# One masked comparison in place of two in the position step of a GNN kernel's edge sort

### What is the reference?

```python
x = _layernorm(x + _L0_gnn_ref(x, src, dst, edge_weight, ...), axis=-1)
x = _layernorm(x + _L1_gnn_ref(x, src, dst, ...), axis=-1)       # two GIN layers
x = _layernorm(x + _L2_gnn_ref(x, edge_index, edge_attr_128, ...), axis=-1)
x = _layernorm(x + _L3_gnn_ref(x, edge_index_t, ...), axis=-1)
# each of them sums over edges by node, for example in L0, called with (src, dst):
feat_neigh = jax.ops.segment_sum(edge_val[:, None] * feat_in[edge_col], edge_row, num_segments=n)
```

### Which lines change?

Counting used up to two instructions for a column: one comparison over the earlier columns of the batch, with its sum in `before`, and one masked comparison over the own column, with its sum in `later`; an addition for each group of ten joined the two. Now one masked comparison covers the earlier columns and the own one, 128 to 640 elements wide, with its sum in `later`. The mask `earlier` becomes 640 wide: ones, and the triangle in its last 128 columns. A column that stands at place jj of its batch reads the last (jj + 1) x 128 columns of it. The tile `before`, its memset with the wait ahead of it, and the addition are gone.

```diff
-        before = take((2, SG))
-        earlier = take((P,), BF16)
+        earlier = take((CG * P,), BF16)
...
-            pool.affine_select(out=earlier[:, :], in_=earlier[:, :], compare_op=ALU.is_gt, fill=0.0, base=0,
+            pool.affine_select(out=earlier[:, (CG - 1) * P:CG * P], in_=earlier[:, (CG - 1) * P:CG * P], compare_op=ALU.is_gt, fill=0.0, base=0,
                                pattern=[[-1, P]], channel_multiplier=1).then_inc(s_const, 1)
...
-            dve.wait_ge(o.stored, 32)
-            ch(dve.memset(before, 0.0))
-
...
                 for j in range(n):
                     c, jj = q * SG + j, j % CG
-                    if jj:
-                        dve.tensor_scalar(unread(q, j)[:, 0:jj * P].rearrange("p (j e) -> p j e", e=P), row_bc[:, q % 4, j - jj:j, 0:P], cell_f[:, c:c + 1], 0.0,
-                                          ALU.is_equal, ALU.add, accum_out=before[:, q % 2, j:j + 1])
-                    dve.scalar_tensor_tensor(out=unread(q, j)[:, jj * P:(jj + 1) * P], in0=row_bc[:, q % 4, j, 0:P], scalar=cell_f[:, c:c + 1],
-                                             in1=earlier[:, :], op0=ALU.is_equal, op1=ALU.mult, accum_out=later[:, q % 2, j:j + 1])
+                    w = (jj + 1) * P
+                    dve.scalar_tensor_tensor(out=unread(q, j).rearrange("p (j e) -> p j e", e=P), in0=row_bc[:, q % 4, j - jj:j + 1, 0:P], scalar=cell_f[:, c:c + 1],
+                                             in1=earlier[:, (CG - 1 - jj) * P:CG * P].rearrange("p (j e) -> p j e", e=P),
+                                             op0=ALU.is_equal, op1=ALU.mult, accum_out=later[:, q % 2, j:j + 1])
...
-                ch(dve.tensor_tensor(later[:, q % 2, 0:n], later[:, q % 2, 0:n], before[:, q % 2, 0:n], ALU.add))
```

### Where does the old version spend its time?

How to read it: one execution, slowest core, us unless ns; L and a number is a source line. 1 busy time by engine, 2 the same in 40 slices (tenths; PEclk the granted TensorE clock), 3 DMA queues, 4 the chain that set the end, 5 groups by cost and what they waited for, 6 DMA issues and landing times.

```text
span 13334.4 us, 242061 instructions
## 1 busy us (share of the span) xinstructions
PE 7825.9 (59%) x49340; PEld 5918.8 (44%) x49341; DVE 10078.8 (76%) x42759; ACT 2938.1 (22%) x9903; POOL 6752.9 (51%) x7116
## 2 busy tenths in 40 slices
PE   5000000344444489999899999788888874444442
PEld 4000000343333355555555555488888863444442
DVE  8888887454444489999889999778888875566566
ACT  1000000000000043333333333356666640000000
POOL 2777777777777700000000000077777747777774
PEclk5555555555555589999999999899999985555555
DMA  4545555913111223333223333344444553333333
GB/s 119 177 153 154 157 158 156 68 51 52 52 52 52 65 77 83 83 83 83 66 74 84 84 84 84 99 129 130 131 130 131 130 136 80 80 80 80 80 80 86
DMA packets 1553069, 1311.87 MB, mean 98 GB/s; under 512 B 420058, under 2 KB 1415933, under 8 KB 1552285
## 3 DMA queue, kind: packets, MB, share of 16 engines
q1 hardware_dynamic: 1095700, 715.85, 21.8%
q0 software_dynamic: 224352, 469.74, 13.2%
q10 hardware_dynamic: 232626, 122.48, 3.5%
HBM read 1133.89 MB, written 173.47 MB: 98 GB/s over the span
## 4 chain that ended last, share of the span: by engine, by line
POOL 25%; DVE 21%; issue 13%; DVEq 3%; PE 2%; DMA 1%; ACT 1%; SPq 0%; ACTq 0%; POOLq 0%
POOL work L894 25%; DVE work L2029 14%; DVE work L2026 3%; DVE big L2039 2%; DVEq L2013 1%; DVEq L167 1%; DVE work L2022 0%; PE ps L1450 0%; DVE work L1972 0%; DVE work L1966 0%; PE ps L1470 0%; DMA x_tab<-work 0%; PE ps L1437 0%; DVEq L2039 0%; DVEq L2024 0%
## 5 line engine op out<-in xcount | busy, mean ns | idle before, releaser
L894 POOL DMA_INDIRECT work<-q_tab,pay_a x1760 | 1672.4, 950 | 2495.9 <-DVE big L1781 1960.1
L2029 DVE TENSOR_SCALAR work<-work 128x512 bf16<-128x512 f16 x9024 | 2564.6, 349 | 1.0 <-PE ps L1392 1.0
L1778 DVE TENSOR_TENSOR big<-big,ps 128x128 f32 (+1 forms) x5280 | 1499.8, 284 | 1322.9 <-PE ps L1267 930.5
L1392 PE MATMUL ps<-work 128*96 128x512 bf16 x9024 | 2392.7, 388 | 3.9
L894 POOL DMA_INDIRECT work<-h_tab,pay_a x1760 | 1671.0, 949 | 668.8 <-issue 535.9
L894 POOL DMA_INDIRECT work<-in_x_dram,pay_a x1760 | 1694.0, 963 | 545.1 <-issue 534.9
L861 POOL DMA_INDIRECT edges_a<-work,big x1660 | 1607.2, 968 | 557.5 <-issue 510.0
L1267 PE MATMUL ps<-work 128*128 128x128 f32 x3520 | 901.9, 438 | 1453.8 <-DMA work<-in_x_dram,pay_a 847.4
L1043 ACT ACTIVATE work<-ps 128x384 bf16<-128x384 f32 x2256 | 1105.8, 490 | 2428.5 <-PE ps L1383 2428.5
L1542 PE MATMUL ps<-work 128*128 128x129 f32 x3520 | 917.1, 442 | 1218.8 <-DVE work L1770 1218.8
L1267 PEld LDWEIGHTS ps<-work 128*128 128x128 f32 x3520 | 778.9, 326 | 1565.8 <-issue 1490.3
(11 more groups left out here) (380 smaller groups left out, 13799.6 us busy)
## 6 DMA issues: line engine op xcount, KB each, us to landing
work<-pair_lo SPq DMA_DIRECT2D x2256, 128.0 KB
work<-edges_a SPq DMA_DIRECT2D x440, 256.0 KB
work<-lo_rows SPq DMA_DIRECT2D x880, 128.0 KB
pay_a<-key_rows SPq DMA_DIRECT2D x166, 640.0 KB
work<-in_edge_attr_dram ACTq DMA_DIRECT2D x166, 640.0 KB
work<-in_x_dram,pay_a POOLq DMA_INDIRECT x1760
work<-q_tab,pay_a POOLq DMA_INDIRECT x1760
work<-h_tab,pay_a POOLq DMA_INDIRECT x1760
```

The lines of the kernel that those rows point to most:

```text
L894: pool.indirect_dma_start(out=ring[:, at:at + width], out_offset=None, in_=table, in_offset=bass.IndirectOffsetOnAxis(ap=pay[:, e, 1:2], a ...
L1392: m = pe.matmul(ps[0:H3, 4 + kk // QUADS_G, :], lhsT=pair_msg[:, kk % 4, j * H3:(j + 1) * H3], rhs=pair_hot[:, kk % 4, j, :], start=kk % Q ...
L1778: dve.tensor_tensor(o, o, tile_sums, ALU.add).then_inc(p.acc, 1)
L2029: ins = dve.tensor_scalar(pair_hot[:, k % 4, j, :], iota_s[:, :], pair_at[:, k * 4 + j:k * 4 + j + 1], None, ALU.is_equal)
```

### How long did it take before?

| | before |
|---|---|
| time, median of 3 runs | 13339.75 us (13336.13 to 13341.8) |
| profiled execution, its own time | 13336.13 us |
| span of its core | 13334.4 us |
| VectorE busy over the span | 10078.8 us (76%), 42759 instructions |
| GpSimd busy over the span | 6752.9 us (51%) |
| TensorE busy over the span | 7825.9 us (59%) |

### What was predicted before the run?

The prediction took GpSimd's 1660 scatters to set the end of the sorting stage, with VectorE's saving of about 230 us off that path. Its sum was 0 to -5 us, giving 13336 us, range 13318 to 13350 us.

### Did it help?

Change in run time: +0.51%.

| | before | after |
|---|---|---|
| time, median of 5 runs | 13339.75 us (13329.6 to 13341.8) | 13404.71 us (13401.78 to 13410.98) |
| ratio to before | | 1.0051, 95% interval 1.0036 to 1.0065 |
| span of the profiled execution | 13334.4 us | 13398.5 us |
| VectorE busy, instructions | 10078.8 us, 42759 | 9874.1 us, 39935 |
| GpSimd busy | 6752.9 us | 6840.5 us |

What follows compares the result with a forecast made beforehand.

Steps and rivals of the forecast that it cites:

- GpSimd's scatters, not VectorE's positions, set the end of the sort: Sorting stage: GpSimd's 1660 scatters take 2117 us; VectorE's last positions are ready 132 us before the last scatter.
- VectorE would save about 230 us: VectorE in the sorting stage: 0.6 us less for each of 332 batches, plus 167 additions saved, off the critical path.
- VectorE running ahead would bunch the loads of key rows onto the attribute loads: Sorting stage, the slower side: GpSimd's 23.2 us of attribute waits triple, giving 13386 us; slower by over 0.2%: chance 0.03.
- what overlap with VectorE costs GpSimd could move by 17 us at most: GpSimd's scatters in the sort: mean 968 ns against median 958 ns is 17 us in all, overlap perhaps a part.
- 0 to -5 us in its sum: Whole kernel: the predicted total change, from a possible small gain in GpSimd's scatters; VectorE's saving counts for nothing.
- nothing behind the sort was expected to move: Stages after the sort: the prediction gives no term for them; it places the change in the sorting stage.

### Why was the prediction wrong?

The main cause: the merged comparison reads two tensors in SBUF, the keys and the mask, where the wide comparison before it read one. A scatter that GpSimd starts while such an instruction of 256 to 640 elements runs, 0.12 us or more after it began, waits until just before VectorE's next instruction: in the kernel after this held for 299 of 299. The mean of 1660 scatters rose from 968 to 1021 ns, 88 us in all, on the engine that sets the end of the sort. Between 380 and 2240 us the scatters' time over 0.957 us each came to 94 us (18 us before). Of it, 72 us stood in scatters that had started in a merged comparison, and 19 us (9 us before) in those that met the 1280-wide comparison by which VectorE asks TensorE for the cells' starts. With everything else as in the changed kernel and the mask read from PSUM, none of 430 was held up, the mean was 960 ns and the kernel took 13305.7 us instead of 13404.7 us; the same kernel with the mask back in SBUF took 13402.5 us. The kernel before, with its comparisons kept apart and only the wide one multiplied by a second SBUF tensor, of ones, had scatters of 1073 ns and took 13498.2 us, though VectorE had no less to do (10095.2 us busy against 10078.8 us) and its wide comparison was hardly longer (754 ns for 512 elements against 739 ns).

- The prediction said that GpSimd's scatters, not VectorE's positions, set the end of the sort. That held: VectorE lost 205 us of work and the sort ended 82 us later; GpSimd's waits for positions came to 5.2 us, while VectorE's wait for ScalarE's square roots grew from 145 to 379 us.
- It said that VectorE would save about 230 us. The busy time fell by 204.7 us. Right in kind and near in size.
- It feared that VectorE running ahead would bunch the loads of key rows onto the attribute loads. GpSimd's waits for attributes went from 23.2 to 18.6 us. This did not happen.
- It said that what overlap with VectorE costs GpSimd could move by 17 us at most, the whole of its mean over its median, and only to the better: 0 to -5 us in its sum. This is the step that failed: the scatters took 88 us more. The 17 us measured the interference of the kernel as it stood, where the wide comparisons had one tensor input; they are no bound for other instructions. The change made every one of 1661 comparisons, up to 640 elements wide, of the kind with two tensor inputs, which until then had been 128 wide. The cost of the new form was worked out for the engine that runs it, and not for the engine beside it.
- A second, smaller miss: nothing behind the sort was expected to move. The first of the two summing loops of layer 1 took 1759 us instead of 1774 us, and the stages between the sort and that loop gave another 4 us. In that loop VectorE's idle time between two of its own lines, 280 times, fell from 77.3 to 61.9 us. All three kernels with the merged comparison have the short loop (1758 to 1759 us), and the kernel before with its wide comparison multiplied by a second SBUF tensor, of ones, whose VectorE program is as long as before, has the long one (1774.0 us). So in these kernels the short loop goes with the shorter program ahead of it and not with the speed of the scatters. Its cause was not tried and stays open. The two gains are why the kernel lost 65 us and not 82.

The Trainium skill, "SBUF — State Buffer", section "Who interferes with whom", says that a VectorE instruction with two SBUF inputs contends with a GpSimd instruction that reads SBUF, and that the one that comes second is held until the first has finished. The runs agree: a scatter that starts 0.13 us into a 512-wide comparison takes 1.46 us with the second input in SBUF and 0.95 us with it in PSUM. The same section infers that `tensor_tensor` leaves DMAs issued by GpSimd alone; the scatters here, issued by GpSimd, take 1.05 us in the mean against 0.96 us where they start 0.7 to 0.9 us into an 896-wide `tensor_tensor` of the self branch with two SBUF inputs (14 scatters, all held up); the measurement decides. Another 14 start just ahead of the next such instruction and take 0.96 us. The scatters take their positions from SBUF. That this read is what waits is likely by the first of these rules, but no run here separates it.

### What carries over to other kernels?

When GpSimd is the engine that sets the pace and it issues indirect DMAs, look at what VectorE runs beside it before its instructions are merged. A long instruction with one SBUF tensor and a short one with two can be better than one long instruction with two, though VectorE is busy for longer. Or put the constant operand into PSUM, which here gave both VectorE's saving and undisturbed scatters, 13305.7 us against 13334.5 us before. A mean above the median, on instructions that should all cost the same, is the sign of it: sort them by what the other engine was running when they started.

### What did the runs show of the hardware?

- A scatter's wait counts as busy time of GpSimd. It shows in the mean and in no row of waits: mean 968 and median 958 ns before, 1021 and 958 ns after, 1073 and 961 ns with the comparisons of the kernel before kept apart and the wide one given a second SBUF input.
- The wait lasts about until VectorE starts its next instruction: 0.28 us left gave 0.22 us more, 0.54 us left gave 0.50 us more. Which of the two comes first decides: 251 scatters that started no later than 0.07 us after a wide merged comparison were not held up, 299 that started 0.12 us or more after it all were. A scatter that starts in an instruction whose second input is in PSUM took 0.95 to 0.96 us.
- The two engines fall into step, so the cost is not the random overlap. For the kernel before with a second SBUF input to its wide comparison, an estimate of 1000 to 1020 ns from the lengths of the instructions met 1073 ns, 105 ns over before where 32 to 52 ns were expected.
- The place of the mask had almost no price on VectorE itself: 880 ns for 640 elements with the mask in PSUM as 32-bit floats, 887 ns with it in SBUF as bfloat16.
- The 1280-wide TENSOR_SCALAR with one tensor input holds scatters up too: 60 scatters that started in it took 1.28 us in the mean after the change. Before it met 25 of them (1.30 us). Falling into step differently is a part of the loss, 19.4 us against 8.7 us. The one-input comparison of 512 elements held up none (144 scatters, 0.1 us in all). What sets the two apart was not tried; in the kernel before, the first passes 1280 elements in 0.55 us, the second 512 in 0.74 us.
